# Soft slots, the way in: ScalarE's combining exponential and TensorE's turns placed ahead of the next block's logits

### What is the reference?

```python
logits = (jnp.einsum('tzd,ed->tze', x, phi_w) + phi_b).reshape(t, z, n, p)   # n=64, p=32
D = jax.nn.softmax(logits, axis=3)          # dispatch weights, over the slots of an expert
C = jax.nn.softmax(logits, axis=2)          # combine weights, over the experts
X_tilde = jnp.einsum('tznp,tzd->npd', D, x)
...
Y = jnp.einsum('tznp,npH->tzH', C, Y_tilde)
```

### What does the change do?

It permutes instructions and adds none. On TensorE, `turn(n)` comes before `logits(n + 2)`. On ScalarE, `exp_combine(n)` and `store_turned(n)` (and, for every fourth block, `widen`) come before `store(n + 2)`. VectorE, GpSimd and the DMA queue keep their lists. The banks are handed out in TensorE's new order.

```diff
@@ TensorE @@
             for n in range(BLK):
+                turn(n)
                 if n + 2 < BLK:
                     logits(n + 2)
-                turn(n)
                 if n % TB == 0 and n > 0:
                     turn_factor(n // TB - 1)
                 add_slots(n)
@@ ScalarE @@
             for n in range(BLK):
+                exp_combine(n)
+                store_turned(n)
+                if n % TB == 0 and n > 0:
+                    widen(n // TB - 1)
                 if n + 2 < BLK:
                     store(n + 2)
-                if n % TB == 0 and n > 0:
-                    widen(n // TB - 1)
-                exp_combine(n)
-                store_turned(n)
                 if n % TB == 0 and n > 0:
                     store_factor(n // TB - 1)
                 if n + 1 < BLK:
                     exp_dispatch(n + 1)
```

### What does the profiler show before the change?

One profiled execution on the slowest core, in us unless ns is written; L12 is line 12 of the kernel. 1 busy time (PEld: TensorE's weight loads), 2 busy tenths in 40 slices (PEclk: granted clock), 3 DMA queues, 4 the chain that ended last, 5 costly groups with the idle time before them and its releaser, 6 DMA issues. The chain is left out here.

```text
span 1549.3 us, 22310 instructions
## 1 busy us (share of the span) xinstructions
PE 1177.5 (76%) x8632; PEld 795.8 (51%) x8632; DVE 886.3 (57%) x1502; ACT 580.6 (37%) x1156; POOL 664.7 (43%) x639
## 2 busy tenths in 40 slices
PE   5135869986588688687999997798788669857864
PEld 3013647875365477643555555533333338635554
DVE  2775953333665311267778773379899849355222
ACT  3013113222277444242555554145556540225221
POOL 0016522332245166344555553158677828030162
PEclk8557999997689899898999998589899979968898
DMA  4901002002001255303000000001111238010242
GB/s 167 368 29 43 1 22 62 24 26 60 1 19 40 92 179 176 120 0 137 3 2 3 2 3 2 1 27 81 55 82 82 82 123 338 11 33 1 70 131 92
DMA packets 49580, 107.98 MB, mean 70 GB/s; under 512 B 6147, under 2 KB 35715, under 8 KB 44326
## 3 DMA queue, kind: packets, MB, share of 16 engines
q1 hardware_dynamic: 38838, 74.65, 13.5%
q0 software_dynamic: 10640, 31.93, 6.2%
HBM read 75.92 MB, written 40.32 MB: 75 GB/s over the span
## 5 line engine op out<-in xcount | busy, mean ns | idle before, releaser
L2190 DVE TENSOR_REDUCE work<-banks 128x3 f32<-128x384 f32 x256 | 124.6, 551 | 53.3 <-PE banks L2079 53.3
L493 POOL DMA_INDIRECT slots<-work,slot_of x80 | 78.9, 987 | 146.7 <-SPq L523 68.8
L2147 ACT ACTIVATE work<-banks 128x384 f32<-128x384 f32 x256 | 104.9, 495 | 98.3 <-PE banks L2102 98.3
L2235 POOL TENSOR_SCALAR_AFFINE_SELECT work<-work 128x512 f32<-128x512 f32 x128 | 78.6, 638 | 63.3 <-ACT work L2147 63.3
L1471 PE MATMUL banks<-work 128*128 128x256 f32 x296 | 75.4, 399 | 38.2 <-DMA work<-in_l_rows,work 38.2
L1559 POOL DMA_INDIRECT choice_out<-work x74 | 72.0, 973 | 42.5 <-DVE work L1535 21.3
L2692 POOL TENSOR_TENSOR work<-work 128x2048 f32<-128x2048 f32 x16 | 72.8, 4547 | 27.8 <-DVE work L2658 27.8
L1276 DVE TENSOR_TENSOR work<-work,banks 128x384 f32<-128x384 f32 x64 | 31.2, 488 | 89.2 <-PE banks L1211 77.0
L1471 PEld LDWEIGHTS banks<-work 128*128 128x128 f32 x296 | 55.4, 197 | 51.2 <-issue 26.7
L1288 POOL DMA_INDIRECT choice_out<-work x40 | 38.5, 963 | 94.3 <-DVE work L1268 84.6
L2535 PE MATMUL banks<-big_a,xn 128*128 128x512 f32 x128 | 76.4, 681 | 0.0
(11 more groups left out here) (436 smaller groups left out, 3077.8 us busy)
## 6 DMA issues: line engine op xcount, KB each, us to landing
combine<-big_b SPq DMA_DIRECT2D x16, 1024.0 KB, 3.8
big_a<-combine SPq DMA_DIRECT2D x12, 1024.0 KB, 6.9
work<-choice_out SPq DMA_DIRECT2D x20, 256.0 KB, 4.3
work<-slots SPq DMA_DIRECT2D x37, 130.0 KB, 3.0
big_a<-in_expert_w SPq DMA_DIRECT2D x1, 4096.0 KB, 15.2
big_b<-combine SPq DMA_DIRECT2D x4, 1024.0 KB, 5.9
slots<-in_empty SPq DMA_DIRECT2D x1, 2990.0 KB, 28.6
slots<-in_empty SPq DMA_DIRECT2D x1, 2600.0 KB, 10.5
```

Of the source, the lines that this page charges most:

```text
L493: return pool.indirect_dma_start(core.dram[f"slots{layer}"], bass.IndirectOffsetOnAxis(ap=core.slot_of[:, n:n + 1], axis=0), core.rows_sen ...
L2147: act.activation(pt[:, w % P_RING, g, :], ps[:, banks_of["turned", n], 0:W3], ACT.Exp).then_inc(exp_ready, 1)
L2190: dve.tensor_reduce(m[:, j, g, :], ps[:, banks_of["score", n], 0:W3].rearrange("p (a k) -> p a k", a=3), AX.X, ALU.max, negate=True).then_ ...
L2235: ins = pool.affine_select(a, a, [[0, GROUPS], [1, P]], ALU.is_ge, 0.0, base=0, channel_multiplier=-1)
```

### What were the times without the change?

| what | value |
|---|---|
| median of 3 runs | 1551.79 us |
| profiled execution: its time, its span | 1551.08 us, 1549.3 us |
| busy share of the span: PE, DVE, ACT, POOL | 76%, 57%, 37%, 43% |
| stage, start of the first maxima (L2648) | 1017.38 us |
| stage, start of the sums L2667 of block 0 and of block 15 | 1027.59 us, 1235.55 us |
| stage, start of the clipping of the slots (L2684) | 1247.30 us |

### Faster or slower?

Run time went up by 1.5%.

The kernel with the change took 1575.37 us (median of 4 runs, 1572.79 to 1577.12), the kernel before 1552.20 us beside it; the ratio is 1.0148 with a 95% interval of 1.0129 to 1.0168. The forecast was 1556 us, range 1549 to 1563. The direction was forecast, the size was not: +23 us instead of +4.

The account below looks back on a forecast made before the run. VectorE was taken as nearly the bound. A first step of 17.2 us, six pairs (168.6), 12.85 and about 11 made 209.7, +1.7 us; slow turns added about 2: 1556 us expected, range 1549 to 1563.

Parts of the forecast that it names:

- about 1 us a block: VectorE's waiting in this stage before the change, some 15 us in all, which a better order could give back.
- 12.84 us as what VectorE needs for a block: VectorE's time from one L2667 to the next when nothing is awaited, against 13.86 us measured before the change.
- a wait for the stores of the logits: VectorE, wanting the next logits at 21.5 us of a 23.9 us chain, would wait about 2.4 us in two blocks.
- The length of the chain: Loop of subtraction, shift, exponential, turns, logits and stores, then on to the next L2667: 28.1 us for two blocks.
- GpSimd's shift: Chain link L2692, taken to follow VectorE's subtraction, which ends about 8.65 us after L2667 starts; the shift takes 4.53 us.
- The turns were taken at 2.5 us: TensorE's turns, the chain link between the exponential and the next logits, taken at 2.5 us.
- The logits were taken at 6.2 us: Chain link from the first matmul of the logits to the end of their last store, 6.2 us.
- The first block, forecast 17.2 us: First step of the stage, growing by 4.4 us to about 17.2, since logits(2) must wait for the first shift.
- the last, forecast 11: Last step of the stage, about 11 us (-1.8), as no logits remain and the exponential comes early.
- the forecast of the stage (209.7): Sum of the stage's fifteen steps with the change, 209.7 us, +1.7 us against before.
- 2 us for the low clock: Turns, now on the loop, sometimes run slower than 2.5 us at a low granted clock: another 2 us or so.
- The rival: Faster logit handover overlaps turns and logits by 2 us; VectorE 12.84 a block, kernel about 1543 us; chance of faster 0.18.

### Why the prediction had the direction and missed the size

**The main cause.** The change puts TensorE's next logits behind the turns of this block, and the turns wait for ScalarE's exponential, which waits for GpSimd's shift. The logits need none of that, yet VectorE's next maxima need them. This chain is longer than what VectorE has to do in the meantime, so it waits 4.7 to 6.0 us in every second block, 38.9 us in all. In exchange the waits of the kernel before went, which were worth 12.5 us. The stage grew by 25.9 us, within 0.5 us the difference of the two. With TensorE's logits and ScalarE's copies of the turned weights put back in their old order, and the exponential alone left ahead, these waits were gone and the kernel took 1535.5 us, against 1575.4 with the whole change and 1549 to 1552 before. So the moved exponential is worth about 14 us, and the reordering of TensorE with its copies turns that into a loss of 23. The two halves of that reordering hang together by the four banks and were not run apart.

**That about 1 us a block was to be gained from VectorE's waits: right.** The forecast took 12.84 us as what VectorE needs for a block; with the exponential alone moved, the fifteen blocks took 195.5 us instead of 208.0. The forecast also named the chain that takes this gain away, and that it would show as a wait for the stores of the logits; it put that wait at 2.4 us in two blocks, and it was 4.7 to 6.0.

**The length of the chain, forecast 28.1 us for two blocks: this is the step that failed.** It measured 31.6 us (189.8 us for six pairs). One link was left out, and two terms were too small:

- GpSimd's shift was taken to start when VectorE's subtraction ends. GpSimd has a sum to do first, which starts beside that subtraction and takes 4.4 us instead of 2.4 there. It ends 2.2 us behind the subtraction, and the shift starts then: 13.1 us over the six pairs. With this sum moved ahead of the division it took 2.36 us, the shift started 0.15 us behind the subtraction, and two blocks took 1.6 us less on average; the rest was taken back by the division, which then met the subtraction, and by slower logits. The trace of the kernel before had this in its first blocks: the sum took 4.42 us at 1034.13 and 2.37 us in most later ones, where a wait had kept the two apart.
- The turns were taken at 2.5 us, and took 3.34 to 3.68 in the blocks on the chain; to the first matmul of the logits that is 0.8 to 1.1 us more, 6.0 us over the six pairs. The 2.5 us came from a block in which TensorE had been idle for 2.5 us before them; behind the same gap other blocks of the kernel before had 1.97 us, and some 3.49 to 3.68. In the new order it is idle for 6.5 to 7.0 us before them, and the granted clock of that stretch was 0.50, so 1.2 GHz. Behind a gap of 0.9 us they took 1.97 us at a clock of 1.00. With matmuls that nobody reads put ahead of them, the turns of two blocks took 1.97 us, and their pairs 2.9 and 2.0 us less, though later steps gave it back and the kernel took 1575.0 us. Stretches of the turns of block 4 and of block 5 in the kernel with the change, with the busy time of each engine and the granted clock (PEclk):

```profile
core 0: us, PE busy (x) PEld busy (x) DVE busy (x) ACT busy (x) POOL busy (x), PEclk, DMA share, GB/s
...
1093.80:1097.40 3.60, 3.60 (x17) 3.27 (x17) 3.60 (x2) 1.79 (x3) 3.60 (x2) 0.50 0.02 5
...
1108.90:1110.80 1.90, 1.90 (x17) 1.73 (x17) 1.90 (x1) 1.18 (x3) 0.00 (x0) 1.00 0.00 0
```

- The logits were taken at 6.2 us from their first matmul to the end of the last store. To the start of the maxima they took 6.23 us in three of the six pairs, 6.50 in one and 7.4 in two: 2.7 us over the six. In the two longest the low clock reached into their first product, which took 2.05 us at a granted clock of 0.50, where the next took 1.13 at 1.00:

```profile
1097.92 2.05 PE L2535 MATMUL banks<-big_a,xn 128*128 128x512 f32 x2
...
1100.22 1.13 PE L2535 MATMUL banks<-big_a,xn 128*128 128x512 f32 x2
```

13.1 + 6.0 + 2.7 make 21.8 us; the six pairs took 21.2 us more than forecast, as the way from the maxima to the next sums L2667 was 0.1 us shorter in each than assumed. More than half of the miss is the sum that was left out. The first block, forecast 17.2 us, took 18.4 (its turns took 3.64), and the last, forecast 11, took 12.8, since the sum met the subtraction there too and VectorE waited 2.25 us for it: with the pairs 24.1 us, all that the forecast of the stage (209.7) lacked to 233.8.

The Trainium skill, GPSIMD Engine Reference, section Key points, says that GpSimd shares its SBUF interfaces with VectorE and that VectorE's instructions with two SBUF inputs contend with it. The trace agrees: the subtraction reads two tiles in SBUF, and beside it the sum took 4.39 to 4.42 us against 2.36 elsewhere; beside VectorE's reductions, which read one, GpSimd's division kept its 3.65 us.

The Trainium skill, TensorE: Matmul & The Clock Gate, section "HAM oscillation — how this bites in real kernels", describes short bursts of matmuls with a longer wait for a DMA between them, so that each burst starts at the low clock. Here the wait is one for ScalarE's exponential, and the trace agrees for every second block (3.34 to 3.68 us for the turns behind a gap of 6.5 to 7.0 us, 1.97 behind one of 0.9).

**The range of 1549 to 1563 us: too narrow.** It allowed 2 us for the low clock, which cost about 8.5 us more than the forecast's terms over the six pairs, and nothing for an instruction of GpSimd in the chain.

**The rival, that logits and turns overlap by 2 us and the kernel falls to 1543: it did not come.** The first matmul of the logits began 0.07 us ahead of the end of the turns (1129.86 and 1129.93). The kernel fell below 1543 us only with the logits ahead of the turns again.

### What carries over to other kernels?

When a chain is moved forward, look at what is now behind it on each engine: work that needs nothing from the chain (here the next logits) must not be put behind it, and moving the one instruction that was late (here the exponential, -14 us) can be all that the change was good for. When a new chain is summed, go through every instruction that an engine has in its list between two links, not only the links. And take each duration from a block in the state that the new order makes: an instruction with two durations in the trace, such as 2.4 and 4.4 us, is a term to be explained before the sum. Moving it elsewhere in its engine's list can close another loop: with the sum ahead of the division, the loop through GpSimd took 14.83 us a block.

### What did the runs show of the hardware?

- When an instruction of GpSimd and VectorE's subtraction of two SBUF tiles met, the later one ended about its own length behind the earlier, whichever came first. With the change the sum started 0.23 us behind the subtraction (1115.35 and 1115.12) and ended 2.23 us behind its end; its duration alone is 2.36. With the sum moved ahead of the division, the division came first (1058.95 to 1062.60), and the subtraction from 1060.17 took 4.58 us instead of 2.4, ending 2.15 us behind the division.
- In the kernel with the exponential alone moved, this collision took place in nearly every block (4.40 to 4.42 us, fifteen times) and no block was longer for it than 12.87 us, but for those with an extra reciprocal of 0.95 us.
- With TensorE kept busy ahead of the turns they took 1.97 us behind an idle time of 2.65 us in block 4 of that run, but 3.33 behind one of 2.60 in block 2, and without filler 3.57 behind 3.07 in block 7. The stage got no shorter.
